# Reordering the first batch of two cross-attention stages in a fused two-layer decoder kernel

## The chip, the cores and the metric

The kernel is one launch on one core of a Trainium2 chip. The metric is the device time of one execution in microseconds. The program is written by hand: every engine has its own instruction list, and the lists meet only through semaphores. The engines are TensorE (PE in the rows, with PEld for its weight loads), VectorE (DVE), ScalarE (ACT), GpSimd (POOL) and SyncE (SP), which here only issues DMAs. ACT can issue DMAs too; its issues then stand in rows as ACTq, as those of SP stand as SPq.

## The reference, cut to what matters

Two transformer layers run over x of 16 batches x 256 tokens x 128 features, all in fp32. Each layer is self mixing, cross attention and a feed-forward part, each followed by a residual sum and a layernorm:

```python
x = _layernorm(x + _L0_attn_ref(x, ...))       # self attention, 16 heads of 8
x = _layernorm(x + _L0_xattn_ref(x, ctx_768, ...))   # cross attention, 1601 keys of 96 features
x = _layernorm(x + _L0_ffn_ref(x, ...))        # mixture of experts
x = _layernorm(x + _L1_attn_ref(x, ...))       # state space scan
x = _layernorm(x + _L1_xattn_ref(x, ctx_768, ...))   # cross attention again
x = _layernorm(x + _L1_ffn_ref(x, ...))        # quantised feed-forward with LoRA
```

A cross attention computes q from x, and k and v from the context. It takes softmax(q k^T / sqrt(8)) over 1601 keys for each of 16 heads, multiplies by v, and applies an output projection with a bias. The two cross attentions use the same code and the same tiling, and they are what the change touches.

## The kernel before, in words

`build` calls six stages one after the other, each closed by a barrier over all engines: self attention, cross0, experts, state space, cross1, feed forward. `attention()` serves three of them, with a plan from the class `Attention`.

**The work of one batch in a cross stage.** Heads are taken in four groups (g = 0..3) of four heads. The operations that the plan names are:

- LOAD_C: SP loads the context of a batch, 96 x 1601 fp32 (L333).
- XT: PE transposes x of the batch (L448), ACT copies it out (L579). Q: PE multiplies it by wq (L455), DVE adds the bias bq and scales (L640).
- K(0..2): PE makes the keys in three pieces (L463), DVE copies each out (L636).
- SPLIT_Q, SPLIT_K: each fp32 value is split into three bf16 parts by four dependent instructions (L277 to L283). For batch 0 DVE does it, for later batches POOL.
- STACK_Q (9 DMAs, L348) and STACK_K(g) (9 DMAs, L361) lay the parts out on the partitions, so that one bf16 matmul of 64 rows sums several of the part products. The nine are five for pass 0 and four for pass 1 (`PASSES`). A matmul of the maxima reads pass 0 only, the scores read both. All nine raise one semaphore, and PE waits for all nine before A(g, 0).
- A(g, 0..15): the maxima. PE computes scores of 128 queries against 401 keys for two heads (2 matmuls, L486); DVE reduces them to row maxima (L663). After A(g, 15) DVE reduces once more (L668), POOL splits the result in three bf16 parts (L407 to L413), MT transposes it (PE L502, ACT L586), and ROWS writes it with one DMA (L370) into spare rows of the stacked queries, so that the scores come out with the maximum already taken off.
- B(g, cp, pk): the scores, transposed, for two key chunks and two heads (8 matmuls, L520); ACT takes the exponential of each head's half (2 instructions, L600).
- V(0..2): the values, for key chunks 0 to 3, 4 to 7 and 8 to 12. PE has two matmul instructions for a chunk (8, 8 and 10 in all, L470), DVE copies out (L647, L652).
- PV(g, n), n = 0..12: weights times values for key chunk n (L539). EV, OX, ONT, OUT, BIAS, LN finish the batch.

**What sets the order.** `_schedule` gives every operation a time in half-steps of B; a batch has 56 of them (`slots`). `plan(i)` takes for iteration i every operation of every batch that falls in it, sorts by time, and all engines walk through the same list. Operations of batch 0 in iteration -1 and at the head of iteration 0 therefore run with nothing else beside them; from then on the next batch's keys, values and maxima are spread between the scores of the current one.

XT, Q, K, V, A, MT, OX, ONT and OUT all pass through a PSUM ring of two slots (`ring`, `slot_free`): PE may write the next unit only when the reader (DVE, or ACT for XT, MT and ONT) is done with the unit two before it. The order of the list is the order in the ring.

For batch 0 the list before the change ends, ahead of the first B, as follows (V(0) stands between A(0,14) and A(0,15)):

```
... A(0,14); V(0); A(0,15); A(1,0); A(1,1); A(1,2); A(1,3); MT(0); V(1); A(1,4); ROWS(0); A(1,5); A(1,6); V(2)
iteration 0: B(0,0,0); A(1,7); B(0,0,1); A(1,8); STACK_K(3); XT of batch 1; B(0,1,0); A(1,9); A(1,10); ...
```

**The head of a stage.** SP issues eight DMAs for weights (wq; wk in two pieces; wv in two; wo; bq; bo, L321 to L325), all on one semaphore `w_loaded`, then the context of batch 0. PE waits for all eight and for `w_ready` (five memsets of POOL, three of DVE, L615 and L618) before its first instruction. POOL waits for both too, after its memsets of the query and key buffers (L383).

Of the kernel before, what the change touches and what calls it, by code (L numbers as in the profile page):

```python
# [13 lines left out]
P = 128  # L14
B, S, D = 16, 256, 128
H, DH = 16, 8
# [18 lines left out]
class Attention:  # L35


    def __init__(self, name, keys):
# [31 lines left out]
        self.schedule = self._schedule()  # L70
        self.first_it = min(t // self.slots for t, _ in self.schedule)
# [38 lines left out]
    def plan(self, i):  # L110

        if i not in self._plans:
            out = []
            for t, e in self.schedule:
                off = -(t // self.slots)
                if 0 <= i + off < B:
                    out.append((t % self.slots, off, e))
# [40 lines left out]
def attention(nc, top, cfg, X, ident_f, ident_b, src_T, wts, x_dram=None, ffn_weights=None):  # L158

    n = cfg.name  # L160
    with ExitStack() as ctx:
# [63 lines left out]
        x_in = None if x_dram is None else sem("x_in")  # L225
        w_loaded = sem("w_loaded")
# [27 lines left out]
        LOADED = 16 * (8 if cfg.cross else 6)  # L254
# [62 lines left out]
        def _(sp):  # L317

            for dst, w in ((wq, "wq"), (wk, "wk"), (wv, "wv"), (wo, "wo")):
                n_in = wts[w].shape[0] // 16 * 16  # L320
                sp.dma_start(dst[0:n_in, :], wts[w][0:n_in]).then_inc(w_loaded, 16)  # L321
                if n_in < wts[w].shape[0]:
                    sp.dma_start(dst[n_in:, :], wts[w][n_in:]).then_inc(w_loaded, 16)
            sp.dma_start(bq[:, :], wts["bq"].rearrange("(p o) -> p o", o=1)).then_inc(w_loaded, 16)
            sp.dma_start(bo[:, :], wts["bo"].partition_broadcast(P)).then_inc(w_loaded, 16)  # L325

            for i in iterations:
                for op, ix, off in cfg.plan(i):
# [20 lines left out]
                    elif op == "STACK_K":  # L349
# [8 lines left out]
                        for t, pairs in enumerate(PASSES):  # L358
                            for r, (qa, ka) in enumerate(pairs):
# [74 lines left out]
        def _(pe):  # L434
            pe.wait_ge(w_loaded, LOADED)
            pe.wait_ge(w_ready, READY)

            for i in iterations:
                k = 0
                for op, ix, off in cfg.plan(i):  # L440
# [9 lines left out]
                    elif op == "Q":  # L450
                        if cfg.cross:
# [14 lines left out]
                    elif op == "V":  # L466
                        lo, hi = cfg.chunk_units[ix[0]]
                        for c in range(lo, hi):
# [57 lines left out]
                    elif op == "PV":  # L526
# [3 lines left out]
                        if n_ == 0:  # L530
                            if b * QUADS + g > 0:
                                pe.wait_ge(o_out, gq)
                            if g == 0:
                                pe.wait_ge(by["dve"], cfg.read(i, "V", (len(cfg.chunk_units) - 1,), off))
# [31 lines left out]
        def _(act):  # L566
            act.wait_ge(w_ready, READY)

            for i in iterations:
                k = 0  # L570
                for op, ix, off in cfg.plan(i):
# [6 lines left out]
                    if op == "XT":  # L578
                        act.activation(xT[:, :], R[:, 0:S], ACT.Copy).then_inc(by["act"], 1)  # L579
                        if ffn_weights is not None and b == 0:  # L580
                            ffn_load(ffn_weights, act)
                    elif op == "MT":
# [155 lines left out]
def experts(nc, top, X, ident_f, ident_b, a):  # L738
# [9 lines left out]
    with ExitStack() as ctx:  # L748
# [52 lines left out]
        selected = sem("selected")  # L801
# [27 lines left out]
        def _(pool):  # L829

            pool.memset(sel[:, :, :], 0.0).then_inc(selected, 1)
# [897 lines left out]
```

## Time and profile before

| | us |
|---|---|
| runs | 3743.16, 3737.08, 3737.75 |
| median of the runs | 3737.75 |
| the profiled execution's own time | 3738.05 |
| its span (first to last instruction) | 3736.1 |
| cross0: first weight DMA issued, first B | 330.23, 388.98 |
| cross1: first weight DMA issued, first B | 2260.40, 2319.13 |
| PE busy, share of the span | 3416.9, 91% |
| DVE busy | 2878.3, 77% |
| ACT busy | 2312.5, 62% |
| POOL busy | 1182.9, 32% |

Times in the rows are microseconds from the span's start. A row of the timeline gives start, duration, engine, source line, operation, output<-input and a count of merged instructions; in brackets stands the idle time of the engine before it and what ended it. Rows of windows give for a stretch the busy time of each engine, the granted clock of TensorE (PEclk, 1.00 is full speed, 0.50 half), the mean busy share of the 16 DMA engines, and GB/s. Matmul rows of PE overlap slightly, as the ends of matmuls are modelled: what a group costs is read from the distance between starts.

### The profile page before, as it was taken

The numbers are of one execution on the slowest core, as the hardware profiler recorded it, in microseconds if no ns is written. First come the engines' busy times: TensorE is split into PE (matmuls) and PEld (weight loads), VectorE is DVE, ScalarE is ACT, GpSimd is POOL, SyncE is SP. The second block draws the span as 40 slices with busy tenths as digits, with TensorE's granted clock in tenths as the row PEclk, the third lists the DMA queues.
The fourth block names the chain that finished last, engine by engine and source line by source line (L and its number), as shares of the span: only waits on it lengthen the run. The fifth ranks groups of instructions, "written<-read, shape, count | busy, mean of one in ns | idle before, by whom it ended". The sixth has DMA issues, their size and how long they took to land. (4 is left out here: it accounts for less than half of the span.)

```text
span 3736.1 us, 96496 instructions
## 1 busy us (share of the span) xinstructions
PE 3416.9 (91%) x38874; PEld 1684.4 (45%) x38874; DVE 2878.3 (77%) x3902; ACT 2312.5 (62%) x4560; POOL 1182.9 (32%) x1918
## 2 busy tenths in 40 slices
PE   6885999999999999998999684999999999999998
PEld 3442444444444444445676582444444444444445
DVE  5776788888888888885644996888888888888874
ACT  3663677777777767675333531677777777677773
POOL 5552222232222222212765263332222222332202
PEclk9997999999999999998999896999999999999999
DMA  4222222222322222220000002222322222222310
GB/s 102 76 74 68 55 63 57 57 59 56 71 66 65 55 63 57 56 47 27 1 1 2 1 1 69 61 56 62 75 59 62 55 65 55 61 56 61 69 22 24
DMA packets 159093, 195.26 MB, mean 52 GB/s; under 512 B 31268, under 2 KB 117288, under 8 KB 158392
## 3 DMA queue, kind: packets, MB, share of 16 engines
q1 hardware_dynamic: 158472, 188.49, 21.4%
q8 instruction: 307, 5.03, 0.6%
q14 instruction: 138, 1.13, 0.1%
q10 hardware_dynamic: 176, 0.61, 0.1%
HBM read 27.95 MB, written 2.10 MB: 8 GB/s over the span
## 5 line engine op out<-in xcount | busy, mean ns | idle before, releaser
L600 ACT ACTIVATE cross_Pr<-cross_sT 128x512 f32<-128x512 f32 (+1 forms) x3584 | 1833.6, 563 | 766.7 <-PE cross_sT L520 765.7
L663 DVE TENSOR_REDUCE cross_nm<-cross_ring 128x2 f32<-128x802 f32 x2048 | 1975.0, 991 | 321.1 <-PE cross_ring L486 292.6
L520 PE MATMUL cross_sT<-cross_Q,cross_K 64*128 64x256 bf16 x13312 | 1043.4, 273 | 47.8 <-ACT cross_Pr L600 42.1
L539 PE MATMUL cross_oT<-cross_Pr,cross_V 128*9 128x256 f32 x13312 | 1030.3, 381 | 0.0
L520 PEld LDWEIGHTS cross_sT<-cross_Q,cross_K 64*128 64x128 bf16 x13312 | 511.4, 95 | 769.1 <-ACT cross_Pr L600 636.7
L486 PE MATMUL cross_ring<-cross_K,cross_Q 64*128 64x401 bf16 x4096 | 661.9, 336 | 62.5 <-DMA cross_K<-cross_kparts 33.5
L407 POOL TENSOR_TENSOR cross_mp<-cross_nm,cross_one 128x8 bf16<-128x8 f32 x128 | 25.9, 202 | 1371.8 <-DVE cross_nm L668 1371.8
L539 PEld LDWEIGHTS cross_oT<-cross_Pr,cross_V 128*9 128x9 f32 x13312 | 198.2, 88 | 412.2 <-issue 245.7
L486 PEld LDWEIGHTS cross_ring<-cross_K,cross_Q 64*128 64x128 bf16 x4096 | 199.1, 94 | 203.2 <-DVE cross_nm L663 107.5
L967 ACT ACTIVATE moe_r<-moe_bank 128x512 f32<-128x512 f32 x144 | 85.9, 597 | 188.6 <-PE moe_bank L894 187.2
L857 POOL TENSOR_TENSOR moe_hh<-moe_r,moe_rc 128x512 f32<-128x512 f32 x128 | 169.1, 1326 | 88.2 <-DVE moe_rc L1089 87.5
L600 ACT ACTIVATE self_Pr<-self_sT 128x512 f32<-128x512 f32 x256 | 138.8, 594 | 85.0 <-PE self_sT L520 84.7
L672 DVE TENSOR_REDUCE self_nm<-self_ring 128x4 f32<-128x1024 f32 x128 | 155.3, 1223 | 46.7 <-PE self_ring L493 44.0
L1089 DVE TENSOR_TENSOR moe_rc<-moe_r,moe_bank 128x512 f32<-128x512 f32 x128 | 87.5, 686 | 131.0 <-PE moe_bank L907 130.4
L917 PEld LDWEIGHTS moe_bank<-moe_down,moe_hh 128*128 128x128 f32 x1152 | 150.6, 192 | 54.4 <-issue 40.8
L1245 PE MATMUL ssm_bank<-ssm_diag,ssm_state 128*128 128x128 f32 x1024 | 130.9, 291 | 46.4 <-DVE ssm_state L1366 46.4
L277 POOL TENSOR_TENSOR cross_qparts<-cross_qf,cross_one 128x256 bf16<-128x256 f32 x30 | 18.4, 612 | 485.2 <-DVE cross_qf L640 485.2
L917 PE MATMUL moe_bank<-moe_down,moe_hh 128*128 128x128 f32 x1152 | 152.6, 275 | 1.4 <-POOL moe_hh L857 1.2
L894 PE MATMUL moe_bank<-moe_xT,moe_up 128*128 128x512 f32 x288 | 148.5, 600 | 1.0 <-ACT moe_s L949 1.0
L1366 DVE TENSOR_TENSOR_SCAN ssm_state<-ssm_decay,ssm_dtu 128x2048 f32<-128x2048 f32 x32 | 145.8, 4603 | 4.5 <-ACT ssm_decay L1293 4.4
L1245 PEld LDWEIGHTS ssm_bank<-ssm_diag,ssm_state 128*128 128x128 f32 x1024 | 125.7, 204 | 51.5 <-DVE ssm_state L1366 51.4
L470 PE MATMUL cross_ring<-cross_wv,cross_in 97*128 97x128 f32 (+1 forms) x832 | 124.1, 296 | 21.0 <-DVE cross_nm L663 21.0
(272 smaller groups left out, 3075.2 us busy)
## 6 DMA issues: line engine op xcount, KB each, us to landing
cross_K<-cross_kparts SPq DMA_DIRECT2D x1152, 100.1 KB, 2.3
cross_in<-in_ctx_T_dram SPq DMA_DIRECT2D x32, 600.4 KB, 5.6
self_QK<-self_parts SPq DMA_DIRECT2D x144, 128.0 KB, 2.8
cross_Q<-cross_qparts SPq DMA_DIRECT2D x288, 64.0 KB, 2.1
self_in<-in_x_T_dram SPq DMA_DIRECT2D x16, 128.0 KB, 2.2
cross_Q<-cross_mst SPq DMA_DIRECT2D x128, 16.0 KB, 1.8
out_dram<-X SPq DMA_DIRECT2D x8, 256.0 KB, 2.3
moe_up<-in_moe_up_dram SPq DMA_DIRECT2D x1, 1152.0 KB, 6.0
```

The source lines that it names most:

```text
L470: mm = pe.matmul(R[0:r, (c - lo) * D:(c - lo + 1) * D], sT_in[b % 2][:, s:s + r], wv[:, :], start=True, stop=True)
L486: mm = pe.matmul(R[:, 512 * j:512 * j + cfg.block], Q[ROWS * j:ROWS * (j + 1), pair, 0, t * P:(t + 1) * P], K[ROWS * j:ROWS * (j + 1), pai ...
L520: mm = pe.matmul(sT[0:r, cfg.sT_bank(b, u + j), (c % 2) * S:(c % 2 + 1) * S], K[ROWS * j:ROWS * (j + 1), pair, t, s:s + r], Q[ROWS * j:ROW ...
L539: mm = pe.matmul(oT[32 * j:32 * j + VR, 0:S], V[0:r, b % VB, c, 4 * g + j, :], Pr[0:r, slot, (c % 2) * S:(c % 2 + 1) * S], start=(c == 0), ...
L600: act.activation(Pr[0:r, u % NPR, 0:nc_ * S], sT[0:r, cfg.sT_bank(b, u), 0:nc_ * S], ACT.Exp).then_inc(exped, 1)
L663: dve.tensor_reduce(nm4[:, g % 2, t, :, pk, blk], R.rearrange("p (j n) -> p j n", j=2)[:, :, 0:cfg.block], AX.X, ALU.max, negate=True).the ...
L672: dve.tensor_reduce(nm[:, g % 2, :, :, a].rearrange("p t j -> p j t"), R.rearrange("p (j t n) -> p j t n", j=2, t=QT), AX.X, ALU.max, nega ...
L857: pool.tensor_tensor(hh[:, s, :], r[:, s, :], rc[:, s, :], ALU.mult).then_inc(hidden, 1)
L894: pe.matmul(bank[:, n % UPS, :], up[:, m, :], xT[:, i * BLK:(i + 1) * BLK], start=True, stop=True)\
L917: mm = pe.matmul(bank[:, 5 + i % 2, t * D:(t + 1) * D], hh[:, n % BUFS, t * P:(t + 1) * P], down[:, m, :], start=(first and t == 0), stop= ...
L1245: return pe.matmul(bank[:, tile // BT, (tile % BT) * D:(tile % BT + 1) * D], lhs, rhs, start=first and tile % BT == 0, stop=True, skip_gro ...
L1366: dve.tensor_tensor_scan(state[:, k % BUFS, :], decay[:, k % BUFS, :], dtu[:, h * HALF:(h + 1) * HALF], 0.0, ALU.mult, ALU.add).then_inc(s ...
```

## The change

1. **Weights.** SP issues wq, bq and wk first, on a new semaphore `qk_loaded`; wv, wo and bo follow on `w_loaded`. In a cross stage these four DMAs come one iteration later, which puts the context of batch 0 ahead of them. PE no longer waits for weights before XT: Q of batch 0 waits for `qk_loaded`, V(0) of batch 0 for `w_loaded`. Self attention gets the same split, but there all six weight DMAs still stand ahead of its first input.
2. **First keys from two queues.** For batch 0 and g = 0 of a cross stage, SP issues the five stacking DMAs of pass 0 and ACT the four of pass 1. ACT waits for `rows_set` and `split_k` first.
3. **Order of batch 0.** V(0) moves behind A(1,3). A(1,4), A(1,5) and A(1,6), V(1) and V(2) move behind the first B. MT(0) now stands behind A(1,1). The list becomes:

```
... A(0,14); A(0,15); A(1,0); A(1,1); MT(0); A(1,2); ROWS(0); A(1,3); V(0)
iteration 0: B(0,0,0); A(1,7); B(0,0,1); A(1,4); A(1,8); STACK_K(3); XT of batch 1; B(0,1,0); A(1,5); A(1,9); A(1,10);
BIAS; B(0,1,1); A(1,6); A(1,11); PV(0,0); B(0,2,0); A(1,12); PV(0,1); V(1); Q of batch 1; B(0,2,1); ... PV(0,5); V(2); ...
```

4. **PV waits.** In every batch PV(0,0) waited for all values. Now PV(0,0) waits for V(0), PV(0,4) for V(1) and PV(0,8) for V(2).
5. **Semaphores.** In experts, state space and feed forward, three semaphores are merged into others that count the same events (`selected` and `zeroed` into `consts`, `lora_loaded` into `loaded`).

The plans of batches 1 to 15 and of self attention stay as they are.

```diff
+        self.first = {("A", 1, 0): -4, ("A", 1, 1): -4, ("A", 1, 2): -3, ("A", 1, 3): -2, ("V", 0): -2,
+                      ("A", 1, 4): 1, ("A", 1, 5): 2, ("A", 1, 6): 3, ("V", 1): 4, ("V", 2): 8} if self.cross else {}
...
             for t, e in self.schedule:
+                if i == self.first.get(e, t) // self.slots:
+                    out.append((self.first.get(e, t) % self.slots, -i, e))
                 off = -(t // self.slots)
-                if 0 <= i + off < B:
+                if 0 < i + off < B:
                     out.append((t % self.slots, off, e))
...
-        LOADED = 16 * (8 if cfg.cross else 6)
+        LOADED = 16 * (4 if cfg.cross else 3)
+        LOADED_QK = 16 * (4 if cfg.cross else 3)
...
-            for dst, w in ((wq, "wq"), (wk, "wk"), (wv, "wv"), (wo, "wo")):
+            def weight(dst, w, loaded):
                 n_in = wts[w].shape[0] // 16 * 16
-                sp.dma_start(dst[0:n_in, :], wts[w][0:n_in]).then_inc(w_loaded, 16)
+                sp.dma_start(dst[0:n_in, :], wts[w][0:n_in]).then_inc(loaded, 16)
                 if n_in < wts[w].shape[0]:
-                    sp.dma_start(dst[n_in:, :], wts[w][n_in:]).then_inc(w_loaded, 16)
-            sp.dma_start(bq[:, :], wts["bq"].rearrange("(p o) -> p o", o=1)).then_inc(w_loaded, 16)
-            sp.dma_start(bo[:, :], wts["bo"].partition_broadcast(P)).then_inc(w_loaded, 16)
+                    sp.dma_start(dst[n_in:, :], wts[w][n_in:]).then_inc(loaded, 16)
+
+            weight(wq, "wq", qk_loaded)
+            sp.dma_start(bq[:, :], wts["bq"].rearrange("(p o) -> p o", o=1)).then_inc(qk_loaded, 16)
+            weight(wk, "wk", qk_loaded)
 
             for i in iterations:
+                if i == cfg.first_it + (1 if cfg.cross else 0):
+                    weight(wv, "wv", w_loaded)
+                    weight(wo, "wo", w_loaded)
+                    sp.dma_start(bo[:, :], wts["bo"].partition_broadcast(P)).then_inc(w_loaded, 16)
...
                         for t, pairs in enumerate(PASSES):
+                            if cfg.cross and b == 0 and g == 0 and t == 1:
+                                continue
...
-            pe.wait_ge(w_loaded, LOADED)
             pe.wait_ge(w_ready, READY)
...
                     elif op == "Q":
+                        if b == 0:
+                            pe.wait_ge(qk_loaded, LOADED_QK)
...
                         lo, hi = cfg.chunk_units[ix[0]]
+                        if b == 0 and lo == 0:
+                            pe.wait_ge(w_loaded, LOADED)
...
-                            if g == 0:
-                                pe.wait_ge(by["dve"], cfg.read(i, "V", (len(cfg.chunk_units) - 1,), off))
+                        if g == 0:
+                            for m, (lo, hi) in enumerate(cfg.chunk_units):
+                                if lo in cfg.bursts[n_]:
+                                    pe.wait_ge(by["dve"], cfg.read(i, "V", (m,), off))
...
+                    elif op == "STACK_K" and cfg.cross and b == 0 and ix[0] == 0:
+                        act.wait_ge(rows_set, cfg.qbufs + cfg.kbufs)
+                        act.wait_ge(split_k, SK)
+                        for r, (qa, ka) in enumerate(PASSES[1]):
+                            act.dma_start(Ks[0][r:P:DH, 0:KG, 1, 0:NK], kparts[0:KP, ka, 0:NK])\
+                               .then_inc(stacked_k[0], 16)
```

## Rows read from the trace of the kernel before

**Rows 1.** Windows of cross0: stretch, its length, busy time of each engine, clock, DMA.

```profile
361.00:389.00 28.00, 18.55 (x76) 8.14 (x78) 22.36 (x26) 0.37 (x1) 1.49 (x5) 0.50 0.50 115
389.00:394.00 5.00, 4.46 (x41) 2.08 (x42) 3.36 (x5) 3.31 (x7) 0.00 (x0) 0.71 0.05 12
...
424.00:434.00 10.00, 9.92 (x140) 3.95 (x132) 8.56 (x9) 7.82 (x18) 0.62 (x4) 1.00 0.33 75
```

**Rows 2.** Timeline of cross0's head: weights, context, first queries and keys.

```profile
332.97 1.39 DVE L618 MEMSET cross_in<- 1x1601 f32 x1 [0.28 <-issue]
333.02 0.43 SPq L325 DMA_DIRECT2D cross_bo<-in_cross_bo_dram  x1
333.50 0.43 SPq L333 DMA_DIRECT2D cross_in<-in_ctx_T_dram  x1
...
336.85 0.69 PE L448 MATMUL cross_ring<-ident_f,X 128*128 128x128 f32 x2 [9.91 <-DMA cross_bo<-in_cross_bo_dram]
...
339.08 5.69 PE L463 MATMUL cross_ring<-cross_in,cross_wk 97*128 97x512 f32 x8
...
341.64 0.68 DVE L636 COPY cross_kf<-cross_ring 128x512 f32<-128x512 f32 x1
```

**Rows 3.** Stacking the first keys: timeline, one window, and the page's DMA issues.

```profile
353.50 5.67 SPq L361 DMA_DIRECT2D cross_K<-cross_kparts  x9
...
360.99 0.85 PE L486 MATMUL cross_ring<-cross_K,cross_Q 64*128 64x401 bf16 x4 [16.22 <-DMA cross_K<-cross_kparts]
...
357.02:357.65 0.63, 0.00 (x0) 0.00 (x0) 0.00 (x0) 0.00 (x0) 0.00 (x0) 0.50 0.73 163
...
cross_K<-cross_kparts SPq DMA_DIRECT2D x1152, 100.1 KB, 2.3
...
cross_Q<-cross_mst SPq DMA_DIRECT2D x128, 16.0 KB, 1.8
```

**Rows 4.** Timeline from the first maxima to B(0,0,0) and B(0,2,0) of cross0.

```profile
361.55 13.59 DVE L663 TENSOR_REDUCE cross_nm<-cross_ring 128x2 f32<-128x802 f32 x15 [8.13 <-PE cross_ring L486]
...
376.42 0.69 DVE L647 COPY cross_V<-cross_ring 128x512 f32<-128x512 f32 x1 [1.27 <-PE cross_ring L470]
...
378.04 0.19 DVE L668 TENSOR_REDUCE cross_nm<-cross_nm 128x8 f32<-128x32 f32 x1
...
379.25 0.20 POOL L413 TENSOR_TENSOR cross_mp<-cross_mres,cross_mp 128x8 bf16<-128x8 f32 x1
...
380.99 0.39 PE L502 MATMUL cross_ring<-ident_b,cross_mp 128*32 128x128 bf16 x2 [0.38 <-DVE cross_nm L663]
...
381.81 0.54 SPq L370 DMA_DIRECT2D cross_Q<-cross_mst  x1
...
386.55 2.50 PE L470 MATMUL cross_ring<-cross_wv,cross_in 97*128 97x128 f32 x10 [0.38 <-DVE cross_nm L663]
388.98 1.04 PE L520 MATMUL cross_sT<-cross_Q,cross_K 64*128 64x256 bf16 x8
...
395.40 0.61 PE L520 MATMUL cross_sT<-cross_Q,cross_K 64*128 64x256 bf16 x8
```

**Rows 5.** Timeline of PE in the steady part: V(0), then B, A, PV.

```profile
543.03 1.16 PE L470 MATMUL cross_ring<-cross_wv,cross_in 97*128 97x128 f32 x8
544.13 0.61 PE L520 MATMUL cross_sT<-cross_Q,cross_K 64*128 64x256 bf16 x8
544.57 0.33 PE L486 MATMUL cross_ring<-cross_K,cross_Q 64*128 64x401 bf16 x2
544.84 0.62 PE L539 MATMUL cross_oT<-cross_Pr,cross_V 128*9 128x256 f32 x8
545.42 0.61 PE L520 MATMUL cross_sT<-cross_Q,cross_K 64*128 64x256 bf16 x8
```

**Rows 6.** The same, at a PV(0,0), the one PV with three waits.

```profile
645.05 0.34 PE L486 MATMUL cross_ring<-cross_K,cross_Q 64*128 64x401 bf16 x2
645.33 0.62 PE L539 MATMUL cross_oT<-cross_Pr,cross_V 128*9 128x256 f32 x8
```

More of the change, by code:

```diff
@@ L225, in attention @@
         x_in = None if x_dram is None else sem("x_in")
+        qk_loaded = sem("qk_loaded")
         w_loaded = sem("w_loaded")
@@ L800, in experts @@
         c_took = sem("c_took")
-        selected = sem("selected")
         spread = sem("spread")
@@ L829, in _ @@
         def _(pool):
-            pool.memset(sel[:, :, :], 0.0).then_inc(selected, 1)
+            pool.memset(sel[:, :, :], 0.0).then_inc(consts, 1)
             pool.memset(half_neg[:, :], -0.5).then_inc(consts, 1)
@@ L836, in _ @@
                     v = sel[:, :, e * MI:(e + 1) * MI]
-                    pool.wait_ge(selected, 1 + part * (P // MI) + e)
+                    pool.wait_ge(consts, 3 + part * (P // MI) + e)
                     pool.affine_select(out=v, in_=v, compare_op=ALU.not_equal, fill=1.0,
                                        base=-(part * NE + e), pattern=[[-(P // MI), NC], [0, MI]],
-                                       channel_multiplier=1).then_inc(selected, 1)
-            pool.wait_ge(consts, 2)
+                                       channel_multiplier=1).then_inc(consts, 1)
             def roots(i):
@@ L901, in widen @@
                 if q == 0:
-                    pe.wait_ge(selected, 1 + PARTS * P // MI)
+                    pe.wait_ge(consts, 3 + PARTS * P // MI)
                 if m == 0 and i * BT % GROUP == 0:
@@ L1177, in state_space @@
         rates = sem("rates")
-        zeroed = sem("zeroed")
         decayed = sem("decayed")
@@ L1208, in _ @@
             for j in range(BUFS):
-                pool.memset(decay[:, j, :].rearrange("p (b s) -> p b s", s=S)[:, :, 0:1], 0.0).then_inc(zeroed, 1)
+                pool.memset(decay[:, j, :].rearrange("p (b s) -> p b s", s=S)[:, :, 0:1], 0.0).then_inc(consts, 1)
             pool.wait_ge(consts, 2)
@@ L1288, in fade @@
                 if k == 0:
-                    act.wait_ge(zeroed, BUFS)
+                    act.wait_ge(consts, 2 + BUFS)
                     act.wait_ge(rates, 2)
@@ L1448, in __init__ @@
         self.loaded = ctx.enter_context(nc.semaphore("ffn_loaded"))
-        self.lora_loaded = ctx.enter_context(nc.semaphore("ffn_lora_loaded"))
         self.measured = ctx.enter_context(nc.semaphore("ffn_measured"))
@@ L1457, in ffn_load @@
     act.dma_start(fw.raw[:, :, :], weights).then_inc(fw.loaded, 16)
-    act.dma_start(fw.lora[:, :], lora).then_inc(fw.lora_loaded, 16)
+    act.dma_start(fw.lora[:, :], lora).then_inc(fw.loaded, 16)
 def ffn_measure(fw, dve):
-    dve.wait_ge(fw.loaded, 16)
+    dve.wait_ge(fw.loaded, 32)
     dve.tensor_reduce(fw.peak[:, :], fw.raw[:, :, :], AX.X, ALU.max, apply_absolute_value=True)\
@@ L1575, in turn @@
                 mm.then_inc(turned, 1)
-            pe.wait_ge(fw.lora_loaded, 16)
+            pe.wait_ge(fw.loaded, 32)
             lora = fw.lora
```

## The prediction

> **What bounds the kernel now.** I read the stretches first. In cross0's steady part PE is busy 9.92 of 10 us at the full clock, 1.00 (2.4 GHz), DVE 8.56 [rows 1]: PE is the bound, and whatever moves the first scores of a stage moves its end by as much, since nothing later has room. Ahead of the first scores it is otherwise: from 361 to 389 PE has 18.55 us of work in 28, at half the clock, 0.50 (1.2 GHz), DVE 22.36 [rows 1]; before 361 PE mostly waits. So I read, in order of time, which wait ends last at each step from the stage's start (330.23) to the first B at 388.98, 58.75 us. The second cross stage repeats these rows within 0.1 us, 1930.15 us later; every term below counts twice. Times are in cross0's clock.
>
> **Term 1, weights.** PE's first matmul starts at 336.85, released by the bo load, issued at 333.02 as the last of eight [rows 2]. With the change it needs only the memsets, the last of which is DVE's, ending at 332.97 + 1.39 = 334.36 [rows 2]. So XT starts near 334.45, 2.4 us earlier. Q follows by dependent work and comes 2.4 earlier too, if wq, bq and wk are in. They are the first four of eight issues that take 333.50 - 330.23 = 3.27 us, 0.41 each, so wk's last piece is issued near 331.5, three microseconds before XT. K needs the context. It is issued at 333.50 and K starts at 339.08, so it lands in at most 5.6 us [rows 2]. Now four weight DMAs come after it, not before: it is issued near 331.9 and may land as late as 337.5. K(0) needs two of the eight K instructions, some 1.7 us at this clock: 339.2. DVE wants its result at 341.64 - 2.4 = 339.24 [rows 2], after Q's copy and splits. Just in time. I take **-2.4**; if the context decides the gain is no less than the 1.6 us that its issue moves forward. wv, wo and bo are now issued behind the context; V(0), their first reader on PE, comes 40 us later. POOL waits for them as well, but behind its memset of the keys, so that cover is 8 us thick. In self attention the load of x_T stays seventh in SP's order and is what the first matmul waits for: 0.
>
> **Term 2, two queues.** SP issues nine stacking DMAs in 5.67 us, 0.63 each; the first A starts 7.49 us after the first issue, that is 8 x 0.63 = 5.04 to the last issue and 2.3 to its landing [rows 3]. Were issue the only limit, five on SP would end it at 4 x 0.63 + 2.3 = 4.8, and the gain would be 2.5. But in the window of one such DMA the 16 engines are busy 0.73 of 0.63 us, 0.46 us for each [rows 3]. Nine take 4.1 us however they are issued. Of one DMA's 2.3 us, 0.46 is transfer and 1.85 start and completion, so both queues together need at least 1.85 + 4.1 = 5.95 us, against 7.4: a gain of 1.4. I take **-1.4**, the smaller limit, because the share of 0.73 leaves room for only 1.4 times the rate. The ends are 2.5 and 0.
> The Trainium skill (DMA: Bandwidth & Descriptors, Issuing engines are not separate DMA queues) says that issuing on several engines at once saves only sequencer time, usually little beside the DMA. Read strictly that makes this term 0 and the total below 2.8 us smaller; here the sequencer's 0.63 us is longer than the engines' 0.46, which speaks for a gain.
> ACT has nothing in its list between XT and MT(0), so its wait for split_k and four issues delay no one. SP reaches the 600 KB context of batch 1, and the next 18 stacking DMAs, 2.5 us sooner.
>
> **Term 3, the order.** The 15 maxima run on DVE at 13.59 / 15 = 0.906 us, ending at 375.14; V(0) then cuts in, and the last reduction L668 comes only at 378.04 [rows 4]. Without V(0), A(0,15) ends at 376.05 and L668 runs at 376.09, 1.95 earlier. POOL's four instructions end 1.4 us after L668 starts (379.45 [rows 4]); now 377.50. MT starts at 380.99 because it stands behind A(1,3) in the ring [rows 4]. Behind A(1,1) it waits for POOL and runs at 377.55, and the ROWS DMA goes out 0.82 us later, 378.4, as now (381.81 - 380.99). It lands 1.8 us after its issue [rows 3], at 380.2. Meanwhile PE does A(1,2) when A(1,1) is reduced, 378.05, then A(1,3); DVE reduces A(1,2) until 379.6. V(0) goes in at 379.65 and takes 8/10 of the 2.5 us of V(2) at this clock [rows 4]: the first B starts at 381.7, not 388.98, **-7.3**. The row of maxima has landed 1.5 us before that, so this does not decide.
> Terms 1 to 3 bring the first B forward by 11.1 us.
>
> **Term 4, what is given back behind the first B.** Three A, V(1) and V(2) now run in iteration 0. If only PE counts, an A costs 0.27 (544.57 to 544.84), V(1) 1.10 (543.03 to 544.13), V(2) 10/8 of that, 1.37 [rows 5]: 3.3 us. But DVE needs 0.91 us for an A, and the ring has two slots. Between B(0,0,1) and B(0,2,0) stand seven A in three half-steps. The first, behind B(0,0,1), reaches DVE at 3.1 us from the first B; five are reduced 5 x 0.91 later, with one gap of 0.4 where XT holds a slot, at 8.1; then PE may issue the seventh, and with PV(0,0), 0.9 in all, comes to B(0,2,0) at about 9.1. Today it is 395.40 - 388.98 = 6.4 [rows 4], so the three A cost their 2.7 us of DVE. V(1) finds DVE still behind and adds its 1.1, V(2) its 1.4, and the copies' tail 0.1: **+5.3**. The low end is 3.3. The high end is 6.2, where V(1)'s and V(2)'s copies (1.7 us for both in all) are covered only in half. The clock stood at 0.71 in 389 to 394 [rows 1], so it rose just behind the first B; there DVE is now the bound, and a slower PE costs little.
>
> **Term 5, PV's waits.** Two more waits per batch, 64 in all. A PV with three waits starts 0.28 us behind the start of its A [rows 6], one with a single wait 0.27 [rows 5]. 0, at most 0.01 each, 0.6 us. The merged semaphores count the same events, passed long before: 0, and two memsets of 0.1 us at most.
>
> **Sum.** Per stage -2.4 - 1.4 - 7.3 + 5.3 = -5.8, twice: -11.6 us. The profiled execution took 3738.05 (its span is 3736.1), 0.3 above the median of the runs, 3737.75. From the median: **3726.2**.
>
> **Rivals.**
> *The displaced work fits in PE's gaps* (15%). Term 4 is 3.3 and the two queues reach the issue limit, 2.5: per stage -2.4 - 2.5 - 7.3 + 3.3 = -8.9, 3720.0. For it: PE had 0.54 us and DVE 1.64 us idle in 389 to 394 [rows 1]. Against: DVE's 0.91 us per A in a two-slot ring.
> *The context of batch 1 overtakes ACT's stacks* (16%). SP issues it 3.2 us behind its first stack, with about 1 us of stack data still queued. It is six times a stack, 6 x 0.46 = 2.8 us of all engines. If they serve both queues alternately, and the last ACT stack finishes with it, the first A comes 5.95 + 2.8 = 8.7 us after the first issue, 1.3 later than today. Term 2 turns from -1.4 to +1.3: per stage -3.1, 3731.5, no change by my bound. For it: the engines are 0.73 busy before a second queue is added [rows 3]. Against: only the last ACT stacks are exposed.
> *PE pays for each added wait* (4%), the case that ends slower. PE is 99% busy in the steady part [rows 1], so a wait that stalled its queue would cost in full, 64 times. It decides the sign at 11.6 / 64 = 0.18 us each and passes slower by 0.2% at 19.1 / 64 = 0.30; at 0.35 us, half a PV, it gives 3748.5. Against it stands [rows 6], 0.01 us.
> *The change moves less than it says* (9%): ROWS or the context is late, each by 1 to 2 us, and the first B comes only some 8 us sooner: per stage -2.7, 3732.3.
>
> **How the numbers follow.** My forecast has 56%, the rivals 15, 16, 4 and 9. A measurement of this kernel can tell about 0.2%, 7.5 us, from no change, so faster means below 3730.3. The forecast lies at 0.31%; its own bounds (term 1 1.6 to 2.4, term 4 up to 6.2) leave it at 3729.6 at worst with term 2 kept. Nearly all of the forecast, the first rival and a few of the other cases' hundredths (both stand 1 to 2 us above the bound) lie there: faster 0.76, same 0.20, slower 0.04. The range goes from just under the first rival, 3719, to just past the second, 3732.
>
> **What would show it.** In the profile after: the first XT near 4.2 us behind the first weight issue (now 6.6), ended by no weight DMA; the first A 6.0 us behind the first stack issue (now 7.5); the first B 47.7 us behind the first weight issue (now 58.75), in both stages; the second quarter's first B, or the first EV, gaining only 5.8; a steady batch of unchanged length; experts, state space and feed forward unchanged in length. I am wrong if the first B gains 11 us and the stage less than 3, if ACT's issues take much longer than SP's 0.63 us, or if batches 1 to 15 get longer.

## The result, and the profile after

| | before | after |
|---|---|---|
| median of 14 runs each, us | 3739.20 | 3729.99 |
| lowest to highest | 3736.45 to 3744.15 | 3727.77 to 3735.14 |
| ratio after / before, 95% interval | | 0.9976, 0.9968 to 0.9984 |
| span of the profiled execution | 3736.1 | 3728.1 |

The change is faster by 0.24%, 9.2 us between the medians. That is inside the range and less than the 11.6 us forecast. The page of the kernel after: no engine has less to do, so it is waiting that went.

```profile
span 3728.1 us, 96564 instructions
...
PE 3418.2 (92%) x38874; PEld 1682.9 (45%) x38874; DVE 2878.5 (77%) x3902; ACT 2312.8 (62%) x4560; POOL 1183.0 (32%) x1918
```

The head of cross0, in the timeline. The stage starts at 330.59, so compare distances from there with those of [rows 2] from 330.23:

```profile
332.30 0.32 SPq L346 DMA_DIRECT2D cross_in<-in_ctx_T_dram  x1
...
333.33 1.39 DVE L644 MEMSET cross_in<- 1x1601 f32 x1 [0.28 <-issue]
...
334.77 0.69 PE L462 MATMUL cross_ring<-ident_f,X 128*128 128x128 f32 x2 [7.49 <-DVE cross_in L644]
...
337.45 5.23 PE L479 MATMUL cross_ring<-cross_in,cross_wk 97*128 97x512 f32 x8 [0.17 <-DMA cross_in<-in_ctx_T_dram]
...
339.63 0.68 DVE L662 COPY cross_kf<-cross_ring 128x512 f32<-128x512 f32 x1
```

The first matmul is released by DVE's memset and no longer by a DMA, at 4.18 us (6.62 before). K now waits 0.17 us for the context, as feared, but the first copy of keys still comes at 9.04 us, against 11.41: 2.37 earlier.

The first stacks and the first maximum, which answer to [rows 3]:

```profile
351.50 3.81 SPq L376 DMA_DIRECT2D cross_K<-cross_kparts  x5
351.51 3.07 ACTq L606 DMA_DIRECT2D cross_K<-cross_kparts  x4
...
355.35 1.07 SPq L346 DMA_DIRECT2D cross_in<-in_ctx_T_dram  x1
...
358.32 0.85 PE L504 MATMUL cross_ring<-cross_K,cross_Q 64*128 64x401 bf16 x4 [15.63 <-DMA cross_K<-cross_kparts]
```

From the first issue to the first A it takes 6.82 us, 7.49 before. Each issue takes longer, 0.76 us on either queue where SP alone needed 0.63, and the wait behind the last issue grows too: it was 2.4 us to the first A before and is 4.1 now. A window shows the 16 DMA engines while the stacks land:

```profile
353.70:355.20 1.50, 0.00 (x0) 0.00 (x0) 0.00 (x0) 0.00 (x0) 0.00 (x0) 0.50 0.97 190
```

With two queues the DMA engines are busy nearly all the time, at a share of 0.97, and that before the next context is issued (355.35). They move 190 GB/s, where they moved 163 at a share of 0.73 [rows 3].

From the maxima to the first scores, which answer to [rows 4]:

```profile
358.87 14.49 DVE L689 TENSOR_REDUCE cross_nm<-cross_ring 128x2 f32<-128x802 f32 x16 [7.45 <-PE cross_ring L504]
...
374.95 0.37 PE L520 MATMUL cross_ring<-ident_b,cross_mp 128*32 128x128 bf16 x2 [1.01 <-POOL cross_mp L428]
...
375.76 0.54 SPq L385 DMA_DIRECT2D cross_Q<-cross_mst  x1
...
377.05 2.07 PE L488 MATMUL cross_ring<-cross_wv,cross_in 97*128 97x128 f32 x8 [0.75 <-DVE cross_nm L689]
379.06 1.04 PE L538 MATMUL cross_sT<-cross_Q,cross_K 64*128 64x256 bf16 x8
```

Sixteen maxima run without a break, MT is released by POOL, and the first B comes 20.74 us behind the first A, where it came 27.99 behind.

What is new stands behind the first B. Windows of the kernel after (columns as in [rows 1]), then B(0,2,0) and the first K of batch 1; last, the same K in the kernel before:

```profile
386.00:387.00 1.00, 0.68 (x6) 0.43 (x8) 1.00 (x2) 0.01 (x1) 0.00 (x0) 0.50 0.00 0
...
388.00:389.00 1.00, 0.91 (x12) 0.23 (x10) 1.00 (x3) 0.81 (x2) 0.00 (x0) 0.50 0.00 0
...
390.00:391.00 1.00, 1.00 (x17) 0.30 (x11) 0.54 (x1) 0.72 (x2) 0.00 (x0) 1.00 0.00 0
...
389.54 0.71 PE L538 MATMUL cross_sT<-cross_Q,cross_K 64*128 64x256 bf16 x8
...
400.82 1.13 PE L479 MATMUL cross_ring<-cross_in,cross_wk 97*128 97x512 f32 x2
```

```profile
404.35 1.13 PE L463 MATMUL cross_ring<-cross_in,cross_wk 97*128 97x512 f32 x2 [0.37 <-DVE cross_nm L663]
```

DVE is busy all of 386 to 387 and PE is not, still at half clock, 7 us behind the first B. The clock reaches 1.00 only near 390. Before, it did so near 392, but there that was 3 us behind the first B. From here on I use this ladder, each number a distance in us, cross0 / cross1:

| | before | after |
|---|---|---|
| first weight issue to first A | 30.76 / 30.75 | 27.73 / 27.79 |
| first A to first B | 27.99 / 27.98 | 20.74 / 20.74 |
| first B to K of batch 1 | 15.37 / 14.82 | 21.76 / 22.28 |
| first weight issue to first EV | 85.19 / 84.61 | 81.30 / 81.87 |

The first B gains 10.3 and 10.2 us, the first EV 3.9 and 2.7: 6.6 us in both heads, where 11.6 was forecast.

**The rest of the 8.0 us between the two spans** is not at the heads. By stage the spans differ by +0.4 (self), -5.1 (cross0), -1.6 (experts), +0.4 (state space), -1.2 (cross1), -0.9 (feed forward). From first to last EV cross0 gained another 1.20 us and cross1 lost 1.06. Both come in steps. At the largest, one of the two kernels waits for a ROWS DMA at the first B of a later quarter, and the other doesn't. Here the kernel after, then the kernel before, at the same B:

```profile
2772.83 0.61 PE L538 MATMUL cross_sT<-cross_Q,cross_K 64*128 64x256 bf16 x8 [0.63 <-DMA cross_Q<-cross_mst]
```

```profile
2780.81 0.61 PE L520 MATMUL cross_sT<-cross_Q,cross_K 64*128 64x256 bf16 x8
```

Every one of the thirteen traces has 3 to 8 such waits in both stages together. In cross0 they add up to 0.84 us before and to none after, in cross1 to 0.74 and 1.74, so they are most of both differences. That they depend on how ROWS falls among the stacking DMAs is a guess which no run tried. The experts' stage took between 313.7 and 317.7 us in the twelve profiles taken of kernels whose code for it is that of the kernel after. So a microsecond or two of a single profile says nothing on this change, and the experiments below are read at the ladder. Its rungs repeat unequally. First weight issue to first key copy is 9.04 to 9.06 in every kernel with the change, and first A to first B agrees within 0.1 us wherever the list ahead of the first B is the same and nothing is added. First stack to first A, on two queues, is 6.74 to 6.93, once 7.10. First B to K is the loosest: kernels with the same list there, fill_dense aside, have 20.9 to 22.3, by when the clock rises (see ctx_behind).

### The profile page after: what moved, and what is told of

Same layout as the page of the kernel before. It is cut to its first block and busy times, and to the rows that moved or that the text cites. A ratio compares the mean times of both kernels' runs of the same rounds, so it can differ in the third digit from the quotient of the medians.

```text
span 3728.1 us, 96564 instructions
## 1 busy us (share of the span) xinstructions
PE 3418.2 (92%) x38874; PEld 1682.9 (45%) x38874; DVE 2878.5 (77%) x3902; ACT 2312.8 (62%) x4560; POOL 1183.0 (32%) x1918
## 6 DMA issues: line engine op xcount, KB each, us to landing
cross_K<-cross_kparts SPq DMA_DIRECT2D x1144, 100.1 KB, 2.3
```

## The experiments

Two theories stood against each other for the lost 1 to 2 us per stage behind the first B. **Ring:** DVE's 0.91 us per maximum in a ring of two sets the stretch, and I had only counted it short. **Clock:** the stretch, waiting on DVE, keeps PE from getting its full clock, and the half clock makes it longer still. All experiments start from the kernel after.

### fill: more work for PE ahead of the first B

```diff
                         mm.then_inc(filled, 1)
+                        if cfg.cross and i < 0 and 16 * g + a >= 8:
+                            for j in range(2):
+                                pe.matmul(sT[:, j, 0:320], Q[ROWS * j:ROWS * (j + 1), pair, 0, 0:P],
+                                          K[ROWS * j:ROWS * (j + 1), pair, 0, 0:320], start=True, stop=True)
```

> The kernel after, with a pair of extra 64-row matmuls of 320 columns (into score banks that nothing uses yet, never read) behind each maximum from A(0,8) to A(1,3) of batch 0, in both cross stages. The extra matmuls fill PE's idle 0.38 us per maximum. In the kernel after, the head takes 27.7 us to the first A, 20.74 from there to the first B, and then 21.8 (cross0) and 22.3 (cross1) to K of batch 1, with the first B at half clock and the first full-clock B 10.5 and 13.9 us later. Theory clock: the stretch behind the first B is long because PE still runs at half clock there; with PE kept busy ahead of it the clock is full by the first B, V(0) takes 1.1 instead of 2.0 us, and first B to K falls to 19 to 20.3 us. Rival ring: the two-slot ring and DVE's 0.91 us per maximum set that stretch; it stays within 0.5 us of 21.8, and only V(0) gets shorter.

One run, 3728.80 us. First B to K is 22.26 / 22.32, and V(0) is no shorter. Windows of this kernel, ahead of and at the first B (377.16):

```profile
366.74:368.74 2.00, 1.72 (x10) 0.26 (x8) 2.00 (x4) 0.00 (x0) 0.00 (x0) 0.50 0.23 50
...
376.74:378.74 2.00, 1.79 (x13) 0.78 (x11) 0.86 (x2) 0.52 (x2) 0.00 (x0) 0.50 0.69 159
```

The clock stayed at 0.50, so the run tells neither theory from the other: the means failed.

### fill_dense: the same, so that PE never idles

```diff
-                        if cfg.cross and i < 0 and 16 * g + a >= 8:
+                        if cfg.cross and i < 0 and 16 * g + a >= 10:
...
-                                pe.matmul(sT[:, j, 0:320], Q[ROWS * j:ROWS * (j + 1), pair, 0, 0:P],
-                                          K[ROWS * j:ROWS * (j + 1), pair, 0, 0:320], start=True, stop=True)
+                                pe.matmul(sT[:, j, 0:512], Q[ROWS * j:ROWS * (j + 1), pair, 0, 0:P],
+                                          K[ROWS * j:ROWS * (j + 1), pair, 0, 0:512], start=True, stop=True)
```

> As the run named fill, but with pairs of 512 columns, from A(0,10) on. The pairs of 320 columns left PE at 1.7 of 2 us busy and the clock at half, first B to K of batch 1 unchanged. 0.52 + 0.43 us of matmuls per maximum is more than DVE's 0.91, so PE never idles ahead of the first B. Theory clock: the granted clock rises ahead of the first B and first B to K falls from 21.8 to 19 to 20.3 us, with V(0) at 1.1 instead of 2.0. Rival ring: the stretch stays at 21.3 to 22. If the clock stays at half again, the run says nothing on either.

One run, 3731.80 us. Windows of cross1, whose first B stands at 2307.95:

```profile
2297.73:2299.73 2.00, 2.00 (x10) 0.26 (x8) 2.00 (x4) 0.00 (x0) 0.00 (x0) 0.50 0.23 51
...
2301.73:2303.73 2.00, 1.03 (x8) 0.13 (x6) 1.97 (x4) 0.00 (x0) 0.62 (x4) 1.00 0.00 0
...
2307.73:2309.73 2.00, 1.27 (x20) 0.81 (x20) 1.11 (x2) 1.09 (x2) 0.00 (x0) 1.00 0.73 165
...
2311.73:2313.73 2.00, 1.08 (x16) 0.35 (x12) 1.56 (x3) 1.33 (x3) 0.00 (x0) 0.96 0.37 82
2313.73:2315.73 2.00, 1.83 (x18) 0.69 (x18) 2.00 (x3) 0.95 (x2) 0.00 (x0) 0.50 0.00 0
```

PE ran at 2.00 of 2 us, the clock rose, and it was full at the first B. First B to K fell to 20.05 in cross1, from 22.28: at least 2.2 us of it is the clock's part. Before the change it was 14.82, and 20.05 - 14.82 = 5.2 us is left, near the 5.3 that term 4 had for maxima and values. It is no clean measure of the ring, since the clock is at half in part of the stretch. The rows show that too. In the stretch behind the first B PE has 1.08 to 1.27 us of work in 2, and from 2313.73 on, 6 us behind the first B, the clock is at 0.50 again. The new order does not only find a half clock there, it lost a full one. In cross0 the clock had fallen again before the first B, rose about 3 us behind it and was at half once more from 6 to 10 us behind it; the distance is 20.88.

### keep_a: the three maxima back ahead of the first B

```diff
-        self.first = {("A", 1, 0): -4, ("A", 1, 1): -4, ("A", 1, 2): -3, ("A", 1, 3): -2, ("V", 0): -2,
-                      ("A", 1, 4): 1, ("A", 1, 5): 2, ("A", 1, 6): 3, ("V", 1): 4, ("V", 2): 8} if self.cross else {}
+        self.first = {("A", 1, 0): -4, ("A", 1, 1): -4, ("A", 1, 2): -3, ("A", 1, 3): -2, ("A", 1, 4): -2,
+                      ("A", 1, 5): -2, ("A", 1, 6): -2, ("V", 0): -2, ("V", 1): 4, ("V", 2): 8} if self.cross else {}
```

> The kernel after, with A(1,4), A(1,5) and A(1,6) put back ahead of the first B (behind A(1,3), ahead of V(0)); V(1) and V(2) stay behind it. From first A to first B: 20.74 + 3 x 0.90 = 23.45 us. Ring theory: each of the three maxima costs its 0.9 us on either side, so first B to K of batch 1 is 21.8 - 2.7 = 19.1 and first A to first EV stays at 53.6 (cross0) and 54.1 (cross1). Clock theory: without the stretch that waits on DVE, PE is full behind the first B and the clock rises within 3.5 us of it; first B to K is 17.5 to 18.2 and first A to first EV 52.2 to 52.9.

One run, 3731.10 us. First A to first B 23.44 / 23.45; first B to K 18.12 / 17.51. The first B and that K in cross0:

```profile
381.73 1.03 PE L538 MATMUL cross_sT<-cross_Q,cross_K 64*128 64x256 bf16 x8
...
399.85 1.13 PE L479 MATMUL cross_ring<-cross_in,cross_wk 97*128 97x512 f32 x2
```

The three maxima cost 2.7 us ahead of the first B and save 3.6 / 4.8 behind it. By the ring theory it would be 2.7 both times. The first full-clock B comes 5.4 / 3.4 us behind the first B, in the kernel after 10.5 / 13.9. The first EV is at 80.36 / 79.74, 0.9 / 2.1 earlier than in the kernel after. This speaks for the clock theory, with no extra work in the kernel. It also says that moving these three maxima was a loss here. How large a loss depends on the clock: between pass0 and best below, which differ in these maxima alone and where the clock rose early for a while in pass0, first A to first EV differs by only 0.1 / 0.6 us.

### old_order: the weights and the two queues alone

```diff
-        self.first = {("A", 1, 0): -4, ("A", 1, 1): -4, ("A", 1, 2): -3, ("A", 1, 3): -2, ("V", 0): -2,
-                      ("A", 1, 4): 1, ("A", 1, 5): 2, ("A", 1, 6): 3, ("V", 1): 4, ("V", 2): 8} if self.cross else {}
+        self.first = {}
```

> The kernel after with the order of batch 0 as before; the weights split and the two queues stay. First weight issue to first A 27.7 us (weights and queues alone are worth 3.0); first A to first B 27.99; first B to K of batch 1 15.4 or 14.8; first EV 3.0 us earlier than in the kernel before, 82.1 and 81.6. So the new order by itself is worth 27.99 - 20.74 - (21.8 - 15.4) = 0.9 us in cross0 and 7.25 - 7.5 = -0.2 in cross1 if the differences of the two traces hold; had the order's effect been larger, the first EV would be later than 83.

One run, 3733.84 us. First A at 27.74 / 27.67, first A to first B 27.98 / 27.97, first B to K 15.87 / 14.81, first EV at 82.66 / 81.52. The list is that of the kernel before, and 15.87 is 0.5 more than its 15.37: in cross0 the clock rose 5.1 us behind the first B here, 2.9 us behind it there. Weights and queues are thus worth 3.0 / 3.1 us ahead of the first A, of which 2.5 / 3.1 arrive at the first EV, and the new order, by difference to the kernel after, 1.4 / -0.4: 1.0 us in both stages together, though it brings the first B forward by 7.2 in each.

### one_queue: all nine first stacks on SP

```diff
-                            if cfg.cross and b == 0 and g == 0 and t == 1:
-                                continue
...
-                    elif op == "STACK_K" and cfg.cross and b == 0 and ix[0] == 0:
...
-                            act.dma_start(Ks[0][r:P:DH, 0:KG, 1, 0:NK], kparts[0:KP, ka, 0:NK])\
```

> The kernel after, with all nine stacking DMAs of the first keys on SP again. First stack issue to first A: 7.49 us, as in the kernel before, against 6.82 and 6.87 with two queues, and everything behind it 0.65 us later. If the second queue had changed the rest too (context of batch 1 late, rows of maxima late), first A to first EV would differ from 53.6 and 54.1 by more than 0.3.

One run, 3730.36 us. First stack to first A 7.50 / 7.46, as expected: the second queue is worth 0.6 to 0.7 us. First A to first EV is 53.69 / 53.78, 0.1 and 0.3 from the numbers given.

### ctx_behind: the next context out of the way

```diff
-            out += [(-2 * s + 27, ("LOAD_C",))]
+            out += [(-2 * s + 31, ("LOAD_C",))]
```

> The kernel after, with the load of the context of batch b+1 behind STACK_K(1) in SP's list instead of behind STACK_K(0), so that 600 KB no longer follow SP's five first stacks at once. Theory context: the last first stacks wait behind the context's data, so first stack issue to first A falls from 6.8 to 6.0 or less. Rival issue: two queues issuing at once slow each other (SP's five take 3.81 us instead of 3.1, ACT's four 3.07 instead of 2.5), and it stays 6.7 to 6.9.

One run, 3731.37 us. First stack to first A 6.77 / 6.74, against 6.82 / 6.87. SP's tenth issue is now a stack:

```profile
350.69 7.53 SPq L376 DMA_DIRECT2D cross_K<-cross_kparts  x10
350.70 3.07 ACTq L606 DMA_DIRECT2D cross_K<-cross_kparts  x4
...
357.46 0.86 PE L504 MATMUL cross_ring<-cross_K,cross_Q 64*128 64x401 bf16 x4 [16.18 <-DMA cross_K<-cross_kparts]
```

ACT's four still take 3.07 us and the gain is 0.1 at most. The context was not what took term 2's missing 0.7 us. Another stack now follows the first nine on SP, so the run does not leave the DMA engines free behind them; but the window 353.70 to 355.20 of the kernel after shows them full before the context is issued.

The same run holds the plainest comparison for the clock: its two stages have one list and no extra work. Here, 3 to 6 us behind the first B (378.20 and 2304.87), cross0 and then cross1, each with its B(0,2,0):

```profile
381.20:384.20 3.00, 1.64 (x18) 0.63 (x14) 2.46 (x3) 2.09 (x5) 0.00 (x0) 1.00 0.30 68
...
387.90 0.61 PE L538 MATMUL cross_sT<-cross_Q,cross_K 64*128 64x256 bf16 x8
```

```profile
2307.87:2310.87 3.00, 2.24 (x18) 1.03 (x14) 1.89 (x2) 1.39 (x4) 0.00 (x0) 0.50 0.47 103
...
2315.35 1.04 PE L538 MATMUL cross_sT<-cross_Q,cross_K 64*128 64x256 bf16 x8
```

With the clock up in these 3 us B(0,2,0) comes 9.70 us behind the first B, without it 10.48, and K comes 20.90 and 22.18 behind. Over all kernels with this list the distance to B(0,2,0) follows the clock: 10.48 or 10.49 in the nine stages that were at half clock throughout, 9.69 to 9.74 in the four where it was up for about a third of the stretch, 8.73 in cross1 of fill_dense. Why the clock rose early in some and not in others is open.

### pass0: wait for what is read

```diff
+        first_k = sem("first_k")
...
-                                                 kparts[g * KP:(g + 1) * KP, ka, 0:NK]).then_inc(stacked_k[g], 16)
+                                                 kparts[g * KP:(g + 1) * KP, ka, 0:NK])\
+                                        .then_inc(first_k if b == 0 and g == 0 and t == 0 else stacked_k[g], 16)
...
+                            if g == 0 and cfg.cross and b == 0:
+                                pe.wait_ge(first_k, FIRST)
...
                         if cp == 0 and pk == 0:
+                            if cfg.cross and b == 0 and g == 0:
+                                stacked(pe, 0, STK)
```

(`FIRST` is 16 x 5, and `stacked` waits for a count that is lower by `FIRST` on the first semaphore.)

> The kernel after with one queue, where A(0,0) of batch 0 waits only for the five stacking DMAs of pass 0 (a semaphore of their own), and the first B for the four of pass 1. The maxima read pass 0 alone. First stack issue to first A: 4 x 0.63 + 2.3 and 0.1 = 4.95 us if an issue every 0.63 us and a landing of 2.3 set it, against 7.5 with one queue and 6.8 with two; first weight issue to first A 25.9. If the 16 DMA engines' share of 0.73 set it, no later than 5.2. The rest unchanged: first A to first B 20.74.

One run, 3725.72 us.

```profile
350.03 5.67 SPq L382 DMA_DIRECT2D cross_K<-cross_kparts  x9
...
354.96 0.86 PE L513 MATMUL cross_ring<-cross_K,cross_Q 64*128 64x401 bf16 x4 [13.62 <-DMA cross_K<-cross_kparts]
```

4.93 us from issue to first A, on one queue, with SP at its old 0.63 per issue. That is 1.9 less than two queues gave. Four of the nine stacks had never been needed for the first maximum. The first EV is at 78.61 / 78.81, 2.7 / 3.1 us sooner than in the kernel after. Of that 1.9 stands ahead of the first A; the rest stands behind the first B, where the clock rose after 3.0 / 3.4 us, fell, and rose for good after 9.8 / 10.2.

### pv_old: one wait for all values

```diff
-                        if g == 0:
+                        if g == 0 and b > 0 and n_ == 0:
+                            pe.wait_ge(by["dve"], cfg.read(i, "V", (len(cfg.chunk_units) - 1,), off))
+                        if g == 0 and b == 0:
                             for m, (lo, hi) in enumerate(cfg.chunk_units):
```

> The kernel after, where PV(0,0) of batches 1 to 15 waits for all values again (one wait instead of three spread ones). If a spread wait costs PE 0.01 us or less, first EV to last EV of a stage is the same within 0.3 us, not counting waits for the rows of maxima; if it cost 0.1 us, each stage would be 3 us shorter than in the kernel after.

One run, 3733.97 us. Over the first 20 EVs of either stage, which hold no step, the distances to those of the kernel after stay within 0.05 us: the spread waits cost nothing to be seen. Whole stages differ by +2.0 and -0.6, in steps like that at 2772.83, so the expectation's 0.3 us over a whole stage held only between steps.

### best, keep_a_timed, best_fill

`best` is pass0 with the order of keep_a. `best_fill` adds the pairs of 512 columns to it, from A(0,13) on.

> pass0 and keep_a together: one queue, A(0,0) of batch 0 waits for the five stacks of pass 0 only, and A(1,4) to A(1,6) stand ahead of the first B, V(1) and V(2) behind. First weight issue to first A 25.85 us, to first B 25.85 + 23.45 = 49.3, to K of batch 1 49.3 + 17.5 to 18.1 = 66.8 to 67.4, to the first EV 77.9 to 78.5, against 81.3 and 81.9 in the kernel after: 3.1 us per stage, 6.3 in all. If both effects add, 0.9976 becomes 0.9959. Rival: the two gains overlap (what comes early waits for stacks of the second quarter or for the rows of maxima), and the ratio stays at 0.997 or above.

> keep_a, timed. Its first EV comes 0.9 (cross0) and 2.1 us (cross1) sooner than that of the kernel after, so 3.0 us in all: 0.9968 against 0.9976 of the kernel after. If the gain at the head were lost later in the stage, the ratio would be 0.9976 or more. The intervals will hardly tell the two apart.

> best, with pairs of extra 512-column matmuls behind each maximum from A(0,13) to A(1,6) of batch 0. If the clock is full at the first B and stays so, V(0) takes 1.1 us instead of 2.0 and first B to K of batch 1 is 17.3 or less: first EV 76.9 to 77.4, 1 us per stage sooner than best. If the clock falls again where PE waits for the row of maxima (as in fill_dense 44 to 46 us into the stage), nothing is gained, and the extra matmuls delay the first B by up to 0.4 us.

| | median of 5, us | ratio, 95% interval | first B to K | first EV |
|---|---|---|---|---|
| before (9 runs) | 3741.44 | | 15.37 / 14.82 | 85.19 / 84.61 |
| keep_a_timed | 3729.28 | 0.9968, 0.9956 to 0.9981 | 18.11 / 17.53 | 80.35 / 79.78 |
| best | 3724.62 | 0.9958, 0.9945 to 0.9970 | 18.12 / 17.80 | 78.44 / 78.18 |
| best_fill | 3722.98 | 0.9950, 0.9937 to 0.9964 | 16.62 / 16.62 | 76.05 / 76.07 |

Both gains of `best` add at the head: 2.9 and 3.7 us against the kernel after, where 3.1 was expected. In `best_fill` the clock is full at the first B of both stages and stays so:

```profile
375.03:377.03 2.00, 2.00 (x12) 0.27 (x8) 2.00 (x3) 0.00 (x0) 0.00 (x0) 0.50 0.39 90
...
379.03:381.03 2.00, 1.48 (x22) 0.95 (x22) 1.62 (x3) 1.00 (x2) 0.00 (x0) 1.00 0.70 159
381.03:383.03 2.00, 1.86 (x22) 0.80 (x16) 1.25 (x3) 1.79 (x5) 0.00 (x0) 1.00 0.28 63
...
379.39 0.61 PE L553 MATMUL cross_sT<-cross_Q,cross_K 64*128 64x256 bf16 x8
```

The first B is at 48.4 us where it was 49.3 in `best`, in spite of the extra matmuls, since V(0) runs at the full clock: 1.16 us in the row, 2.07 in `best`. The first EV comes 2.4 / 2.1 us sooner than in `best`, twice what was expected. `best` and `best_fill` have lower ratios than the kernel after (0.9968 to 0.9984). The interval of `best_fill` lies wholly below that one, the interval of `best` just reaches into it, and the two overlap each other, so what the extra matmuls do is shown at the head and not by the totals.

## Why the prediction was right or wrong

**The direction, the range and the bound.** Right: a stage begins with waits in order of time, and what moves the first scores, less what is put behind them, arrives at the end. From the first EV on the two kernels run in step but for the ROWS waits. By its own signs it comes off worse: it called itself wrong if the first B gained 11 us and the stage less than 3, and cross1 gained 10.2 and 2.7; it also expected the first A 6.0 us behind the first stack (6.8) and the first EV 5.8 us sooner (3.9 and 2.7).

**Term 1, weights: -2.4 forecast, -2.37 measured.** The memset took the place of the bo load as releaser, and the context landed just in time.

**Term 2, two queues: -1.4 forecast, -0.67 / -0.62 measured.** The limit was named rightly, the DMA engines and not the issue, but its size was wrong. The step "Nine take 4.1 us however they are issued" priced a stack at 0.46 us, from a window in which one queue left the engines room, and read the share of 0.73 as room for 1.4 times the rate. When two queues filled them, the share went to 0.97 and the rate only from 163 to 190 GB/s, 1.2 times. At 190 GB/s 100.1 KB take 0.54 us and nine stacks 4.9; with the prediction's own 1.85 in front that is 6.7 to the last landing, and the first A came at 6.82. This sum is an estimate. The longer issues, 0.76 us, come with it, but the last stack was issued only 0.2 us later than the forecast's 4 x 0.63; it landed late. Here the Trainium skill (DMA: Bandwidth & Descriptors, Issuing engines are not separate DMA queues) was the better guide: it says that issuing on several engines saves little. The trace agrees, with 0.65 us of 7.5. The rival in which the context overtakes ACT's stacks was wrong: the first A came sooner, not 1.3 us later.

**Term 3, the order ahead of the first B: -7.3 forecast, -7.25 measured.** POOL releases MT, and ROWS does not decide.

**Term 4, what is given back: +5.3 forecast, +6.4 and +7.5 measured** (6.39 in first B to K of cross0, 7.46 in cross1). The rows split it at B(0,2,0). That B comes 10.48 us behind the first B in both stages, where 9.1 was forecast, and came 6.41 and 5.86 behind it before. From there to K it is 11.28 and 11.79, before 8.95. So the maxima cost 4.1 and 4.6 us, not 2.7, and the values 2.3 and 2.8, with 2.6 forecast; where the clock was full behind B(0,2,0), in keep_a, best and best_fill, they cost 2.24. The values were priced well. The maxima were priced as if the clock were up: in cross1 of fill_dense, where it was full for most of the stretch, B(0,2,0) came at 8.73 us, near the 9.1 forecast.

The step that failed is the sentence that followed, "so it rose just behind the first B; there DVE is now the bound, and a slower PE costs little". It took the time of the rise from a stretch in which PE was full of work and used it for one in which PE waits for DVE. There the half clock lasted 10.7 and 11.9 us from the first B on. It costs something although DVE is the bound, because DVE waits for PE in between. Two maxima take PE 0.88 us at half clock (0.50 at the full one), and DVE idles meanwhile. Here the same reduction, behind XT of batch 1, in the kernel after at half clock and in cross1 of fill_dense at the full one:

```profile
385.27 4.69 DVE L689 TENSOR_REDUCE cross_nm<-cross_ring 128x2 f32<-128x802 f32 x5 [1.19 <-PE cross_ring L504]
```

```profile
2312.40 4.62 DVE L693 TENSOR_REDUCE cross_nm<-cross_ring 128x2 f32<-128x802 f32 x5 [0.44 <-PE cross_ring L504]
```

About half of what cross1 loses more lies in the kernel before, whose B(0,2,0) came 0.55 us sooner in cross1, with the clock up 1.3 us behind the first B and not 2.9; the prediction took 6.4, the figure of cross0, for both.

**Term 5, the waits of PV: 0, measured 0.** The rival that ends slower had nothing to it.

**The sum.** Per stage -2.4 - 0.65 - 7.25 + 6.4 or 7.5 gives -3.9 and -2.8, and -3.9 and -2.7 is what the first EVs show. The other 2.6 us between 6.6 and the 9.2 of the medians is not explained. It lies within the interval (0.9968 to 0.9984 is 6 to 12 us), and the ROWS waits and the experts' stage vary by that much; whether the change shifts them on the average was not tried. So the total lies nearer to the forecast than its terms earned: what the mechanism gave was 6.6 of 11.6 us, and the rest of the measured 9.2 is luck as far as these runs show.

What stays open: why the pairs of 320 columns, with PE at 1.7 to 1.8 of 2 us busy, left the clock at half, where it rose behind a stretch of 2.00 of 2, and why it rose early for a while in pass0 and in one stage of ctx_behind.

## What to carry to other kernels

Before a load or a stack is spread over queues, look at which part of it the first reader reads, and let it wait for that part alone: here that was worth 2.5 us a stage at the first maximum, nearly four times what the second queue gave. Work moved from a stretch that waits on one engine into the start of a stretch bound by another is paid there at the pace of the engine that becomes the bound, and here, where that left TensorE with gaps, at half its clock too. Price the clock of the new stretch by a row with the same gaps, not by when it rose in the old one.

## What the runs showed of the hardware

- Two queues issuing the same kind of DMA at once filled the 16 DMA engines: share 0.97 and 190 GB/s, where one queue had 0.73 and 163. An issue took 0.76 us on both, 0.63 when SP issued alone; nine stacks were through 0.65 us sooner, not 2.5.
- Nine stages with the same list at half clock throughout agree within 0.01 us from the first B to B(0,2,0), 10.48; with the clock up for part of it the distance was 9.7 or 8.7.
- With PE 1.0 to 1.3 of 2 us busy, the granted clock held at 1.00 for some microseconds and then fell to 0.50 in fill_dense, and it held through 1.48 of 2 us in best_fill.
- Matmuls whose results nobody reads paid for themselves at the head: in best_fill they brought the first B forward by 0.9 us and the first EV by more than 2 in each stage.
